# Attention with exact quantised softmax: ones-matmuls in two halves, maxima turned in another bank, heads unrolled

**Profiler page.** One profiled execution on the slowest core, in us unless ns is written; L12 is line 12 of the kernel. 1 busy time (PEld: TensorE's weight loads), 2 busy tenths in 40 slices (PEclk: granted clock), 3 DMA queues, 4 the chain that ended last, 5 costly groups with the idle time before them and its releaser, 6 DMA issues. The chain is left out here.

```text
span 8253.6 us, 172634 instructions
## 1 busy us (share of the span) xinstructions
PE 7155.2 (87%) x46660; PEld 1982.4 (24%) x46660; DVE 6006.5 (73%) x9927; ACT 5061.4 (61%) x5034; POOL 4011.6 (49%) x2497
## 2 busy tenths in 40 slices
PE   6773799999999999999999999999999986666666
PEld 4331112222222222222222222222222213323333
DVE  4336899998898989989898898989999203333333
ACT  3441027777777777777777777777777862332222
POOL 0110017676676767667676676767677760000000
PEclk6675569999999999999999999999999996777677
DMA  1221000000101010100000100010000010000000
GB/s 55 71 76 34 13 8 11 14 10 14 16 10 14 10 14 10 16 14 10 14 10 14 16 10 14 10 14 12 14 10 9 9 39 18 16 10 10 10 10 5
DMA packets 570252, 142.98 MB, mean 17 GB/s; under 512 B 437910, under 2 KB 559385, under 8 KB 569242
## 3 DMA queue, kind: packets, MB, share of 16 engines
q1 hardware_dynamic: 570138, 141.87, 9.0%
HBM read 85.35 MB, written 44.04 MB: 16 GB/s over the span
## 5 line engine op out<-in xcount | busy, mean ns | idle before, releaser
L769 DVE TENSOR_REDUCE mx<-ps_a 128x512 f32 (+1 forms) x8192 | 5079.1, 684 | 478.5 <-PE ps_a L555 311.7
L713 ACT ACTIVATE y<-ps_s,scale 128x1024 f32<-128x1024 f32 x4096 | 4349.6, 1110 | 1216.2 <-PE ps_s L563 1208.8
L758 POOL TENSOR_SCALAR p_int<-y 128x2048 f16<-128x2048 f32 x2048 | 3886.3, 1898 | 1797.5 <-ACT y L713 1790.2
L555 PE MATMUL ps_a<-k_max,q_op 48*128 (+1 forms) x8192 | 2883.2, 400 | 130.8 <-DMA q_op<-q_parts_dram 111.2
L563 PE MATMUL ps_s<-q_op,k_sum 54*128 54x512 bf16 x8192 | 2745.8, 388 | 165.6 <-DVE mx L769 52.3
L572 PE MATMUL ps_o<-y,ones_z 128*32 128x512 f32 x16384 | 2200.9, 611 | 0.5 <-ACT y L713 0.5
L563 PEld LDWEIGHTS ps_s<-q_op,k_sum 54*128 54x128 bf16 x8192 | 618.9, 93 | 2961.3 <-ACT y L713 1702.0
L581 PE MATMUL ps_o<-p_int,v_tile 128*32 128x512 f16 x8192 | 829.4, 395 | 15.0 <-POOL p_int L758 14.7
L555 PEld LDWEIGHTS ps_a<-k_max,q_op 48*128 48x128 bf16 x8192 | 641.5, 94 | 401.2 <-issue 371.6
L572 PEld LDWEIGHTS ps_o<-y,ones_z 128*32 128x32 f32 x16384 | 333.6, 108 | 515.3 <-issue 484.4
L581 PEld LDWEIGHTS ps_o<-p_int,v_tile 128*32 128x32 f16 x8192 | 210.2, 93 | 840.7 <-issue 763.4
(11 more groups left out here) (241 smaller groups left out, 3195.3 us busy)
## 6 DMA issues: line engine op xcount, KB each, us to landing
k_sum<-k_sum_dram SPq DMA_DIRECT2D x512, 54.0 KB
k_parts_dram<-k_parts_t SPq DMA_DIRECT2D x96, 128.0 KB
k_sum_dram<-k_parts_t SPq DMA_DIRECT2D x192, 64.0 KB
k_max<-k_parts_dram SPq DMA_DIRECT2D x48, 256.0 KB, 6.1
q_op<-q_parts_dram SPq DMA_DIRECT2D x192, 64.0 KB, 2.2
v_tile<-v_int SPq DMA_DIRECT2D x512, 20.0 KB, 2.1
q_parts_dram<-q_parts_t SPq DMA_DIRECT2D x64, 128.0 KB, 1.9
k_x<-ctx SPq DMA_DIRECT2D x32, 256.0 KB, 2.8
```

The lines of the kernel that those rows point to most:

```text
L555: pe.matmul(ps_a[b % BANKS][:, :], q_op[0:MAX_ROWS, c, qb * P:(qb + 1) * P], k_max[:, h % 2, bass.ds(o * (OCT * P) + kh * 512, 512)], star ...
L713: act.activation(y[:, j, half * (QC // 2):(half + 1) * (QC // 2)], ps_s[:, half, :], ACT.Exp, scale=scale[:, j // GRP, j % GRP:j % GRP + 1 ...
L758: pool.tensor_scalar(p_int[:, j % 4, :], y[:, j, :], 255.0, HALF, ALU.mult, ALU.add).then_inc(rounded, 1)
L769: vec.tensor_reduce(mx[:, qb, bass.ds(o * 2 + kh, 1)], ps_a[(qb * 2 + kh) % BANKS][:, :], AX.X, ALU.max).then_inc(a_reduced, 1)
```

**Starting point.**

| | us |
|---|---|
| median of 3 runs (8273.27 to 8276.14) | 8273.41 |
| profiled execution | 8255.33 |
| its span | 8253.6 |
| TensorE busy, over the span | 7155.2 (87%) |
| VectorE busy | 6006.5 (73%) |
| ScalarE busy | 5061.4 (61%) |
| GpSimd busy | 4011.6 (49%) |
| VectorE reductions of `ps_a` (8192) | 5079.1 |
| TensorE ones-matmuls (16384 records, two for each f32 matmul) | 2200.9 |

**Reference program.**

```python
# 16 heads, head size 16; 4096 queries, 8192 keys
q = _fq_sym(q, axis=-1); k = _fq_sym(k, axis=-1); v = _fq_sym(v, axis=2)
attn = jnp.einsum('bhqd,bhkd->bhqk', q, k)
attn = jax.nn.softmax(attn.astype(jnp.float32), axis=-1)
attn = _fq_unsigned(attn, axis=-1)   # s = max/255; round(x/s)*s
out = jnp.einsum('bhqk,bhkd->bhqd', attn, v)
```

**Modification.** Each tile's ones-matmuls are issued as two sets of 256 columns, one between the two halves of the scores and one behind them, two tiles late instead of one. The maxima are turned through `ps_o` at tile 2, no longer through a bank of `ps_a` at tile 4. `mx` has a buffer for each of the two query chunks, and VectorE takes the final maximum after three reductions of the new unit. GpSimd splits the maxima before its first rounding of a unit. The loop over heads is unrolled in every engine; octets 0 and 1 stand outside the loop and the others are looped two at a time. On the DMA queue the stages of k_sum, scale and values come earlier between the stores and the big loads.

```diff
--- before.py
+++ after.py
@@ -463,7 +463,6 @@
     BLOCKS = NOCT * QB * 2
     UNITS = H * NC_
     HALVES = 2 * OCT
-    TURN_AT = 4
     SR = slice(SUM_BASE, SUM_BASE + SUM_ROWS)
     N_DMAS, OUT_DMAS = len(N_PART), 2 * SUB
     with ExitStack() as ctx:
@@ -479,7 +478,7 @@
         p_int = sb("p_int", [P, 4, QC], F16)
         minus_half = sb("minus_half", [P, 512], F16)
         ones_z = sb("ones_z", [P, VT], F32)
-        mx = sb("mx", [P, QB, 2 * NOCT], F32)
+        mx = sb("mx", [P, NC_, QB, 2 * NOCT], F32)
         m = sb("m", [P, QB], F32)
         nm = sb("nm", [P, QB], F32)
         m_part = sb("m_part", [P, SPLITS, QB], BF16)
@@ -509,41 +508,30 @@
         def unit(h, c):
             return h * NC_ + c
 
...
         def over(eng, octet):
 
-            for c in range(NC_):
-                octet(0, 1, c, 0, True)
-                with eng.Fori(1, NOCT) as o:
-                    octet(0, 1, c, o, False)
-            with eng.Fori(1, H - 1) as h:
+            for h in range(H):
+                hm = h + 1 if h + 1 < H else None
                 for c in range(NC_):
-                    octet(h, h + 1, c, 0, True)
-                    with eng.Fori(1, NOCT) as o:
-                        octet(h, h + 1, c, o, False)
-            for c in range(NC_):
-                octet(H - 1, None, c, 0, True)
-                with eng.Fori(1, NOCT) as o:
-                    octet(H - 1, None, c, o, False)
+                    octet(h, hm, c, 0, True)
+                    octet(h, hm, c, 1, False)
+                    with eng.Fori(1, NOCT // 2) as o2:
+                        octet(h, hm, c, o2 * 2, False)
+                        octet(h, hm, c, o2 * 2 + 1, False)
 
         def last_in_bank(b):
 
             return b - BANKS if b >= BANKS else max(n for n in range(QB * 2) if n % BANKS == b) - QB * 2
-
-        def turn_bank():
-            return 4 * (TURN_AT + 1) % BANKS
 
         @block.tensor
         def _(pe):
@@ -565,12 +553,14 @@
                 if part == 1:
                     mm.then_inc(s_ready, 1)
 
-            def sums(oct_no, j):
-
-                pe.wait_ge(exp_done, 2 * (oct_no * OCT + j) + 2 + HALVES)
+            def sums(oct_no, j, half):
+                if half == 0:
+                    pe.wait_ge(exp_done, 2 * (oct_no * OCT + j) + 2 + HALVES)
                 for n in range(SUB):
-                    mm = pe.matmul(ps_o[32 * n:32 * n + VT, :], ones_z[:, :], y[:, j, n * 512:(n + 1) * 512], start=False, stop=False)
-                mm.then_inc(z_done, 1)
+                    mm = pe.matmul(ps_o[32 * n:32 * n + VT, half * 256:(half + 1) * 256], ones_z[:, :],
+                                   y[:, j, n * 512 + half * 256:n * 512 + (half + 1) * 256], start=False, stop=False)
+                if half == 1:
+                    mm.then_inc(z_done, 1)
 
             def pv(oct_no, j, opens, closes):
                 g = j // GRP
@@ -589,8 +579,10 @@
             def turn_maxima(h, c):
 
                 pe.wait_ge(m_step, (unit(h, c) + 1) * M_STEPS)
+                if unit(h, c) > 1:
+                    pe.wait_ge(pv_copied, unit(h, c) - 1)
                 pe.sem_inc(passed["pe"], 1)
-                pe.transpose(ps_a[turn_bank()][:, :].bitcast(BF16)[0:SPLITS * QB, 0:P], m_part[:, :, :].rearrange("p s b -> p (s b)"), ident_b[:, :]).then_inc(n_turned, 1)
+                pe.transpose(ps_o[:, :].bitcast(BF16)[0:SPLITS * QB, 0:P], m_part[:, :, :].rearrange("p s b -> p (s b)"), ident_b[:, :]).then_inc(n_turned, 1)
 
             def products(hs, hm, c, o, j, half):
                 for part in range(2):
@@ -600,41 +592,57 @@
                     if hm is not None:
                         maxima(hm, c, o, 2 * j + half, part)
 
-            def between(u, n, j, first, starts):
+            def between(h, c, n, j, first):
 
                 if not first:
+                    sums(n if j >= 2 else n - 1, (j - 2) % OCT, 0)
+                elif j < 2:
+                    if not start(h, c):
+                        sums(n - 1, OCT - 2 + j, 0)
+                elif j == 4:
+                    sums(n, 0, 1)
+                    sums(n, 1, 0)
+                elif j == 5:
+                    sums(n, 2, 0)
+                    sums(n, 2, 1)
+                elif j == 6:
+                    sums(n, 3, 1)
+                    sums(n, 4, 0)
+                elif j == 7:
+                    sums(n, 5, 0)
+
+            def behind(h, c, n, j, first):
+
+                if not first:
+                    sums(n if j >= 2 else n - 1, (j - 2) % OCT, 1)
                     pv(n if j >= 2 else n - 1, (j - 2) % OCT, False, False)
                 elif j < 2:
-                    if not starts:
+                    if not start(h, c):
+                        sums(n - 1, OCT - 2 + j, 1)
                         pv(n - 1, OCT - 2 + j, False, j == 1)
+                elif j == 2:
+                    if not last(h, c):
+                        turn_maxima(*after(h, c))
                 elif j == 3:
-                    if not starts:
-
-                        pe.wait_ge(pv_copied, u)
+                    if not last(h, c):
+                        pe.wait_ge(n_copied, unit(h, c) + 2)
+                    else:
+                        pe.wait_ge(pv_copied, unit(h, c))
                     pv(n, 0, True, False)
+                    sums(n, 0, 0)
                 elif j == 4:
+                    sums(n, 1, 1)
+                    pv(n, 1, False, False)
+                elif j == 5:
                     pv(n, 2, False, False)
-                    sums(n, 1)
-                elif j > 4:
-                    pv(n, j - 2, False, False)
-
-            def behind(u, n, j, first, starts):
-
-                if not first:
-                    sums(n if j else n - 1, (j - 1) % OCT)
-                elif j == 0:
-                    if not starts:
-                        sums(n - 1, OCT - 1)
-                elif j == 3:
-                    pv(n, 1, False, False)
-                    sums(n, 0)
-                elif j == 4:
-                    sums(n, 2)
-                elif j == 5:
-                    sums(n, 3)
-                    sums(n, 4)
-                elif j > 5:
-                    sums(n, j - 1)
+                    sums(n, 3, 0)
+                elif j == 6:
+                    sums(n, 4, 1)
+                    pv(n, 3, False, False)
+                    pv(n, 4, False, False)
+                elif j == 7:
+                    sums(n, 5, 1)
+                    pv(n, 5, False, False)
 
             def octet(hs, hm, c, o, first):
                 u = unit(hs, c)
@@ -650,18 +658,10 @@
                 for j in range(OCT):
                     if j % GRP == 0:
                         pe.wait_ge(ks_in[j // GRP], (n + 1) * 32)
-                    if first and j == TURN_AT + 1 and not last(hs, c):
-
-                        pe.wait_ge(n_copied, u + 2)
                     products(hs, hm, c, o, j, 0)
-                    between(u, n, j, first, start(hs, c))
+                    between(hs, c, n, j, first)
                     products(hs, hm, c, o, j, 1)
-                    if first and j == TURN_AT and not last(hs, c):
-                        if hm is not None:
-
-                            pe.wait_ge(a_reduced, unit(hm, c) * BLOCKS + last_in_bank(4 * (TURN_AT + 1)) + 1 + BANKS)
-                        turn_maxima(*after(hs, c))
-                    behind(u, n, j, first, start(hs, c))
+                    behind(hs, c, n, j, first)
 
             pe.wait_ge(prepared, 7)
             pe.sem_inc(s_ready, 2)
@@ -679,9 +679,10 @@
                     pe.wait_ge(n_copied, 1)
             over(pe, octet)
             end = UNITS * NOCT - 1
-            sums(end, OCT - 1)
-            pv(end, OCT - 2, False, False)
-            pv(end, OCT - 1, False, True)
+            for j in (OCT - 2, OCT - 1):
+                sums(end, j, 0)
+                sums(end, j, 1)
+                pv(end, j, False, j == OCT - 1)
 
         @block.scalar
         def _(act):
@@ -696,7 +697,7 @@
                 act.wait_ge(n_turned, unit(h, c) + 1)
 
                 act.wait_ge(n_in, unit(h, c) * (N_DMAS * 16) + 16)
-                act.activation(m_T[:, :], ps_a[turn_bank()][:, :].bitcast(BF16)[0:SPLITS * QB, 0:P], ACT.Copy).then_inc(n_copied, 1)
+                act.activation(m_T[:, :], ps_o[:, :].bitcast(BF16)[0:SPLITS * QB, 0:P], ACT.Copy).then_inc(n_copied, 1)
 
             def octet(hs, hm, c, o, first):
                 u = unit(hs, c)
@@ -712,9 +713,9 @@
                             act.wait_ge(rounded, s + 1)
                         act.activation(y[:, j, half * (QC // 2):(half + 1) * (QC // 2)], ps_s[:, half, :], ACT.Exp,
                                        scale=scale[:, j // GRP, j % GRP:j % GRP + 1]).then_inc(exp_done, 1)
-                        if first and (j, half) == (2, 0) and not start(hs, c):
+                        if first and (j, half) == (1, 1) and not start(hs, c):
```

(73 more changed lines are left out.)

**After the run.**

| | before | after |
|---|---|---|
| median, us | 8273.34 (4 runs, 8270.53 to 8276.14) | 7940.01 (4 runs, 7936.89 to 7949.28) |
| span of the profiled execution, us | 8253.6 | 7939.5 |
| mean unit, us | 175.6 | 164.4 |
| octet in the steady part of a unit, us | 21.07 | 20.40 |

The account below looks back on a forecast made before the run. VectorE's maxima reductions were taken to set the pace inside a unit, with losses nearly all around the change of unit. Saving 5.2 us in 30 units, 156 us, from 8273 gave about 8118; predicted 8125 us, 8030 to 8250.

Parts of the forecast that it names:

- In steady octets nothing is gained, VectorE is full there.: Steady octets inside a unit: VectorE's reductions set the pace there, so the change saves 0 us in them.
- 0.654 us a reduction: VectorE where not starved: 25 reductions take 16.34 us, so a unit of 256 needs 167.3 us.
- I leave 3 us of the 8.4 lost.: Change of unit: 175.7 us against VectorE's 167.3 loses 8.4; 3 stay lost as TensorE catches up in tiles 4 to 7.
- 5.2 were forecast: Change of unit: 5.2 us saved in each of 30 units, 156 us; the last two units left alone.
- The waits for k_sum (40.6 us) and ahead of the final maximum (26.4 us): TensorE waiting for k_sum and idle time ahead of find_maxima, over 4460 us, about 25 units; the change attacks both.
- DMA order: DMA queue: k_sum's stage goes ahead of the stores and big loads, against TensorE's 40.6 us of waiting for k_sum.
- The strongest way to a slower kernel: Ones-matmuls, 16 passes a tile instead of 8: at 0.10 us each, kernel ends near 8550 us; slower given 0.18.

**Why the forecast had the direction right and the size wrong.**

The forecast was 8125 us, 8030 to 8250; 7940 us were measured (ratio 0.9599, 0.9582 to 0.9616), 333 us gained instead of 148. The main cause is the halved ones-matmuls, about 178 us in two runs. With whole ones-matmuls again in octets 1 to 7 of each unit, the changed kernel lost 135 us (ratio 0.9762 instead of 0.9599). With whole ones-matmuls in octet 0 alone it lost 43 us. The unrolled heads, the loops by two and the new order of the DMA queue are nearly as large: alone, they made the kernel before 142 us faster (ratio 0.9828, 0.9811 to 0.9844). The new path of the maxima adds 32 us. Each of these differences to the changed kernel is good to some 20 us.

- **"In steady octets nothing is gained, VectorE is full there."** This step failed, and most of the miss of 185 us is here. It took 0.654 us a reduction, read from 25 that stand in the timeline of the kernel before as one stretch of 16.34 us, for VectorE's own pace. But a reduction lasts 0.684 us, and the next may start ahead of its end, 0.60 us after its start (stretches of 4 last 2.48 us: (2.48 - 0.684) / 3); a delay of 0.05 us at each leaves no gap that a timeline shows. After the change VectorE makes 32 reductions in 20.41 us, 0.638 us each, waits included. What set the pace was the cycle between the engines: TensorE's ones-matmuls held it for 1.00 us a tile, VectorE ran out of maxima to reduce, and then TensorE in turn waited about 0.2 us for VectorE to free a bank. In two halves, at two places of the tile, the blocks are short enough: a plain tile falls from 2.61 to 2.44 us, an octet from 21.07 to 20.40. The last two units, which make no maxima, agree. There a tile took 2.39 or 2.40 us with whole ones-matmuls already, and halving brought nothing (322.8 us before for both units, 324.4 after). (That the three banks are the link is read from the rows; more banks weren't tried.) With whole ones-matmuls in the steady octets alone the octet was 21.01 us, 0.61 more than in the changed kernel. 7 x 0.61 x 30 units are 128 us, and the run measured 135. The other 0.06 us of an octet went with looping by two: with the old loops back in the changed kernel it was 20.47 us.
- **"I leave 3 us of the 8.4 lost."** About right in what is saved, mis-sized in what was lost, as the 8.4 us were counted from the 0.654 us. Against 8 octets of 21.07 us, a unit before lost 175.6 - 168.6 = 7.0 us at its change; against 8 octets of 20.40 us, it now loses 164.4 - 163.2 = 1.2 us. That is 5.8 us saved, where 5.2 were forecast (8.4 less 3 are 5.4; the forecast had a slip there, worth 6 us in all). The other 5.4 us a unit, 8 x 0.67, of the 11.2 measured, are those that the forecast put at nothing.
- **The waits for k_sum (40.6 us) and ahead of the final maximum (26.4 us).** The mechanism was right, the price too low: only the waiting was counted, 67 us in 26 units, or 2.6 us a unit. (The forecast spread its waits over 4460 us, about 25 units; the maxima end at 6443.7 us, so it is 4544 us and 26 units. Little hangs on it.) Loops and DMA order alone shortened the kernel before by 4.9 us a unit, 142 us (0.05 us an octet in it, some 10 us in all, are the loops by two). Behind a gap TensorE ran slower for some microseconds. With the old loops put back into the changed kernel, TensorE stood for 3.46 us at a change of head, and then its score matmuls took 0.60 instead of 0.39 us, at a granted clock of 0.63 that had been 1.00: of its two levels, 1.2 and 2.4 GHz, it was mostly on the lower. That kernel was 111 us slower than the changed one. The Trainium skill ("TensorE: Matmul & The Clock Gate", Part 1: The HAM clock gate) states just these two levels, the lower after idling; the trace agrees. Of the jump the Trainium skill ("Runtime: NRT & Kernel Launch", Instruction fetch mechanics) says that instructions are fetched ahead in sequence only, and that a taken branch to a target outside what is held stalls for the fetch. The 3.46 us that end in "issue" and are gone in the unrolled kernel agree with it; that the time is the fetch itself no row here shows.
- **DMA order.** It was named as a saving of the k_sum wait, and it is more: with the old order put back alone, the changed kernel lost 185 of its 333 us. TensorE then waited 113.0 us for k_sum in 25 units, up to 8.6 us a time, and the kernel took 0.9823 of the time before. A faster octet 0 needs its operands earlier, and this transfer was issued behind the big loads.
- **The strongest way to a slower kernel**, that a half-length f32 pass would cost as much as a p_int pass, 0.10 us, didn't come: in the trace both halves of a tile hold TensorE for 1.04 us, 0.065 us a pass, and the whole block did for 1.00.

**What to carry to other kernels.**

Where two engines pass buffers to each other, neither's pace may be read from stretches in which it seems to be full: compare its start-to-start distance with the shortest one that it shows anywhere, and look in the other engine for one long block that the buffers can't bridge. A wait of some microseconds on TensorE costs more than itself: here the granted clock was 0.74, 0.59 and 0.63 in the stretches around gaps of 2.29, 3.33 and 3.46 us, and score matmuls behind each took up to 0.60 us instead of 0.39. Price jumps and late transfers with what follows. And when the first part of a stage gets faster, check again when its loads are issued.

**What the runs showed that was not expected.**

- With heads and octets in their old loops again, the jump back over a whole head cost the changed kernel's TensorE 3.46 us in the case shown and 3.6 us in the mean of 12, while jumps back over one octet cost next to nothing: octets of 20.47 us in single loops, 20.40 us by two. The unrolled kernel has 194052 instructions instead of 172634, and its instruction queues moved 5.5 MB instead of 1.1 (4.19 + 1.31 against 0.75 + 0.36); from 1900 to 6000 us no matmul, no reduction and no exponential waits longer than 0.3 us for "issue".
- Putting the old DMA order into the changed kernel cost 185 us, more than the new loops and the new order together had brought to the kernel before (142 us).
